# One wait ahead of the first adjacency, two orders changed at the start, and two fillers of identity matmuls removed

## The chip, the cores and the metric

The kernel runs on one NeuronCore of one Trainium2 chip. The metric is the device time of one execution in microseconds (us). The engines have their own instruction queues and run in parallel, tied only by semaphores: TensorE (PE in the profile, its weight loads PEld), VectorE (DVE), ScalarE (ACT), GpSimd (POOL), and SyncE (SP), which here only issues the DMAs.

## The reference

Sixteen graphs of 512 nodes with 128 features go through two blocks, each behind a layer norm and a ReLU and added to its input. The first is three steps of a gated graph network, the second a graph attention.

```python
A = (adj != 0).astype(x.dtype)
h = x
for i in range(3):
    m = jnp.einsum('bnd,de->bne', h, weight[i])
    aggr = jnp.einsum('bst,bsd->btd', A, m)
    h = _gru_cell(aggr, h, w_ih, w_hh, b_ih, b_hh)
# _gru_cell: r, z = sigmoid(i_r + h_r), sigmoid(i_z + h_z)
#            n = tanh(i_n + r * h_n);  (1 - z) * n + z * h
...
h = jnp.maximum(_layernorm(x, axis=-1), 0.0)
x = x + _L0_gnn_ref(h, adj, weight, w_ih, w_hh, b_ih, b_hh)
h = jnp.maximum(_layernorm(x, axis=-1), 0.0)
x = x + _L1_gnn_ref(h, adj, W, a)
```

## The kernel before

The graphs go through a pipeline written out by hand. `f(i, k, s)` means: in iteration i, with ring buffer k, step s of the gated network; graph i enters in iteration i, so iteration i does step 0 of graph i, step 1 of graph i-1, step 2 of graph i-2, and the attention of older ones. There are 20 iterations; those from 4 to 14 are alike, those at the start and at the end are incomplete and each has its own order, written line by line for each engine. Every engine runs its list strictly in that order. Functions return without issuing anything where a graph does not exist, so iteration 0 holds only step 0 of graph 0.

A step is this chain. `neighbours` multiplies the state (in natural layout, split in a high and a low part, `nat_hi` and `nat_lo`) by the adjacency `A_ring` into the bank X, eight matmuls. ACT copies X to `agg_hi`, DVE makes `agg_lo` from the rest. For each of the gates R (reset), Z (update) and the candidate, `from_state` multiplies the state `hT_hi`, `hT_lo` by the recurrent weights and `from_neighbours` the aggregate by the input weights, three matmuls each. R and Z hold the sum of both; the candidate has the two apart, in the banks HN (from the state) and IN (from the neighbours). In the text, R-state is `from_state(..., R)` and R-aggregate is `from_neighbours(..., R)`. ACT then makes `hnb` out of HN (`own_candidate`, L410) and `tr` out of R (`reset_gate`, L420); DVE makes `rv` out of both (`reset`, L811), adds IN (`before_tanh`, L821), ACT takes the tanh (`candidate`, L438), DVE mixes it with the old state (`renew` L837, `new_state` L847) and splits the new state (`state_high`, `state_low`). In iteration 0 ACT's order is L510 to L516: `wi_high(0)`, `neighbours_high`, `wi_high(1)`, `own_candidate`, `reset_gate`, `update_gate`, `candidate`.

Ahead of step 0 of graph 0: SP loads x, the adjacency, then the two blocks of weights. DVE takes the statistics of x; POOL turns them into a scale and an offset with four small operations (`norm_scale`, L257 to L263, the last of them writes `off1`); ACT makes the normed `h0` with them in four operations (`normed`, L364). DVE converts the integer adjacency to `A_ring` (`adjacency`, L763), splits the recurrent weights (`whh_high`, `whh_low`, L705 to L713), and splits `h0` (`natural_high0`, `natural_low0`). PE turns `h0` into X (`turn_input`, L1301), ACT copies that to `hT_hi` and `hT`, and PE folds the layer weights with the input weights (`make_wi`, L1235) and then does `neighbours`.

PE runs matmuls of the identity by itself, whose results nobody reads, in three places: 24 at the very start (`busy`, L1224), 11 before `turn_state(1, 1, 1)`, and 5 before `from_state(17, 1, 2, R)` (`idle`, L1230). `idle` waits for the `hnb` of the step before, since it writes the bank HN. In the trace a fp32 matmul of this kind is two records.

The hole at 18 us that the first `idle` fills is where PE waits for the new state of graph 0: there is no other graph in the pipeline yet. The hole at 421 us is where the pipeline runs empty.

Of the kernel before, what the change touches and what calls it, by code (L numbers as in the profile page):

```python
# [27 lines left out]
P = 128  # L28
# [5 lines left out]

def graph_block(nc, x, adj, inner, outer, out):
    B, _, C, D = x.shape
    N = C * P
    LAYERS = 3
# [4 lines left out]
    def on(i, place):  # L43

        return not isinstance(i, int) or 0 <= i - place < B

    def through(i, s):

        if isinstance(i, int):
            return sum(on(j, t) for j in range(i + 1) for t in (2, 1, 0) if j < i or t >= s)  # L50
        return i * 3 - s

    def before(i, s):
        return through(i, s) - on(i, s) if isinstance(i, int) else i * 3 - s - 1

    def steps_before(i, s):
        return not isinstance(i, int) or before(i, s) > 0
# [15 lines left out]
    with ExitStack() as ctx:  # L73
        def sb(name, shape, dt=F32):
            return ctx.enter_context(nc.sbuf_tensor(name, shape, dt))

        def bank(name):
            return ctx.enter_context(nc.psum_tensor(name, [P, 512], F32))

        def sem(name):  # L80
            return ctx.enter_context(nc.semaphore(name))


        ident = sb("ident", [P, P])
# [69 lines left out]
        X, R, Z, HN, IN = (bank(n) for n in ("X", "R", "Z", "HN", "IN"))  # L154
# [17 lines left out]
        st1_done, mr1_done, off1_done, h0_done = (sem(n) for n in ("st1_done", "mr1_done", "off1_done", "h0_done"))  # L172
# [4 lines left out]
        hnb_done, tr_done, tz_done, gn_done = (sem(n) for n in ("hnb_done", "tr_done", "tz_done", "gn_done"))  # L177
# [524 lines left out]
        def _(dve):  # L702
            def whh_high():
                dve.wait_ge(outer_loaded, 16)
                dve.tensor_scalar(whh_hi[:, 0:2 * D], whhT[:, 0:2 * D], 0.5, None, ALU.mult)  # L705
                dve.tensor_scalar(whh_hi[:, 2 * D:], whhT[:, 2 * D:], 0.25, None, ALU.mult).then_inc(whh_hi_done, 1)

            def whh_low():
                dve.wait_ge(whh_hi_done, 1)
                dve.scalar_tensor_tensor(out=whh_lo[:, 0:2 * D], in0=whhT[:, 0:2 * D], scalar=0.5,  # L710
                                         in1=whh_hi[:, 0:2 * D].bitcast(F32), op0=ALU.mult, op1=ALU.subtract)
                dve.scalar_tensor_tensor(out=whh_lo[:, 2 * D:], in0=whhT[:, 2 * D:], scalar=0.25,
                                         in1=whh_hi[:, 2 * D:].bitcast(F32), op0=ALU.mult, op1=ALU.subtract).then_inc(whh_lo_done, 1)  # L713
# [29 lines left out]
            def x_mean(i, k):  # L743

                if on(i, 0):
                    dve.wait_ge(st1_done, (i + 1) * C)
                    if i > 0:
                        dve.wait_ge(mr1_done, i)
                    for c in range(C):
                        dve.bn_aggr(mv1[:, c], st1[:, c]).then_inc(mv1_done, 1)  # L750

            def natural_low0(i, k):

                if on(i, 0):
                    dve.wait_ge(nat_hi_done[0], i + 1)
                    dve.tensor_tensor(nat_lo[0][:], h0[:], nat_hi[0][:].bitcast(F32),
                                      ALU.subtract).then_inc(nat_lo_done[0], 1)

            def adjacency(i, k):

                if on(i, 0):
                    dve.wait_ge(adj_loaded[i % 2], i // 2 * 16 + 16)
                    dve.tensor_scalar(A_ring[:, k], adj_raw[:, k % 2], 0.0, None, ALU.not_equal).then_inc(A_done, 1)  # L763

# [7 lines left out]
            def natural_high0(i, k):  # L772

                if on(i, 0):
                    dve.wait_ge(h0_done, (i + 1) * C)
                    dve.tensor_copy(nat_hi[0][:], h0[:]).then_inc(nat_hi_done[0], 1)
# [7 lines left out]
            def state_low(i, k, s):  # L784

                if on(i, max(s - 1, 0)):
                    if s == 0:
                        dve.wait_ge(hT0_done, i + 1)
                    dve.wait_ge(hi_done[s], i + 1 - max(s - 1, 0))
                    dve.tensor_tensor(hT_lo[s][:], hT[s][:], hT_hi[s][:].bitcast(F32), ALU.subtract).then_inc(lo_done[s], 1)  # L790
# [142 lines left out]
            def full(i):  # L933
# [15 lines left out]
                before_tanh(i, i % RING, 2)  # L949
                probabilities(i, i % RING, 1)  # L950
                adjacency(i, i % RING)
                state_low(i, i % RING, 0)
                x2_mean(i, i % RING)
# [19 lines left out]
            x_stats(0, 0)  # L973
            x_mean(0, 0)
            adjacency(0, 0)
            whh_high()
            whh_low()
            natural_high0(0, 0)
            natural_low0(0, 0)
            state_low(0, 0, 0)  # L980
            wi_low(0)
            attention_vectors()
# [14 lines left out]
            x_stats(2, 2)  # L997
            wi_low(1)
            adjacency(1, 1)
            x_mean(2, 2)  # L1000
            neighbours_low(1, 1, 1)
# [217 lines left out]
        def _(pe):  # L1219
# [3 lines left out]
                for _ in range(24):  # L1223
                    pe.matmul(IN[:, 0:P], ident[:], ident[:], start=True, stop=True)  # L1224

            def idle(i, s, n):

                pe.wait_ge(hnb_done, before(i, s))
                for _ in range(n):
                    pe.matmul(HN[:, 0:P], ident[:], ident[:], start=True, stop=True)  # L1230

            def make_wi(l):

                pe.wait_ge(inner_loaded, 16)
                pe.matmul((G0, G1, G2)[l][:, 0:3 * D], wlT[:, l * D:(l + 1) * D], wihT, start=True, stop=True).then_inc(wi_made[l], 1)  # L1235
# [6 lines left out]
            def three(acc, w_hi, w_lo, v_hi, v_lo, start, stop):  # L1242


                pe.matmul(acc[:], w_lo, v_hi, start=start, stop=False)  # L1245
                pe.matmul(acc[:], w_hi, v_lo, start=False, stop=False)  # L1246
                return pe.matmul(acc[:], w_hi, v_hi, start=False, stop=stop)  # L1247
# [17 lines left out]
            def from_state(i, k, s, acc):  # L1265

                if on(i, s):
                    j, used = (2, hnb_done) if acc is HN else (0, tr_done) if acc is R else (1, tz_done)
                    pe.wait_ge(lo_done[s], i - (s - 1 if s else -1))
                    pe.wait_ge(hi_done[s], i - (s - 1 if s else -1))  # L1270
                    if not steps_before(i, s):
                        pe.wait_ge(whh_lo_done, 1)
                        if acc is Z:
                            pe.wait_ge(wa_done, 1)
                    if steps_before(i, s):
                        pe.wait_ge(used, before(i, s))
                    cols = slice(j * D, (j + 1) * D)
                    mm = three(acc, whh_hi[:, cols], whh_lo[:, cols], hT_hi[s][:], hT_lo[s][:], True, acc is HN)
                    if acc is HN:
                        mm.then_inc(hn_mm, 1)  # L1280

            def from_neighbours(i, k, s, acc):

                if on(i, s):
                    j, done = (0, r_mm) if acc is R else (1, z_mm) if acc is Z else (2, in_mm)
                    pe.wait_ge(agg_lo_done, through(i, s))
                    if not on(i, s + 1):
                        pe.wait_ge(wi_lo_done[s], 1)
                    if acc is IN and steps_before(i, s):
                        pe.wait_ge(npre_done, before(i, s))  # L1290
                    cols = slice(j * D, (j + 1) * D)
                    three(acc, wi_hi[:, s, cols], wi_lo[:, s, cols], agg_hi[:], agg_lo[:], acc is IN, True).then_inc(done, 1)
# [11 lines left out]
            def turn_state(i, k, s):  # L1304


                if on(i, 1):
                    pe.wait_ge(h_done, through(i - 1, 0) if s == 1 else through(i, 1))
                    pe.wait_ge(agg_lo_done, through(i, 2) if s == 1 else through(i, 0))
                    for c in range(C):  # L1310
                        mm = pe.transpose(X[:, c * P:(c + 1) * P], hT[s][:, c * P:(c + 1) * P], ident[:])  # L1311
                    mm.then_inc(turned[s], 1)
# [127 lines left out]
            neighbours(0, 0, 0)  # L1440
            from_state(0, 0, 0, Z)
            from_state(0, 0, 0, R)
            from_state(0, 0, 0, HN)
            from_neighbours(0, 0, 0, R)
            from_neighbours(0, 0, 0, IN)
            from_neighbours(0, 0, 0, Z)
            make_wi(2)
            idle(1, 1, 11)
            turn_state(1, 1, 1)
            from_state(1, 1, 1, Z)  # L1450
            neighbours(1, 1, 1)
# [132 lines left out]
            project(16, 0, 0, 4)  # L1584
            neighbour_terms(17, 1)
            turn_state(16, 0, 2)
            idle(17, 2, 5)
            from_state(17, 1, 2, R)
            turn_result(17, 1)
            from_state(17, 1, 2, Z)  # L1590
# [69 lines left out]
```

## Time and profile before

| | us |
|---|---|
| median of 3 runs | 462.97 (462.83 to 462.98) |
| the profiled execution's own time | 462.99 |
| its span, first to last instruction | 461.1 |
| PE busy | 449.4 (97%) |
| DVE busy | 423.1 (92%) |
| ACT busy | 352.6 (76%) |
| POOL busy | 159.3 (35%) |
| mean granted TensorE clock | 0.998 of full speed |

Between the span and the time lie 1.9 us that no instruction fills. A row of a timeline has the start, the duration, the engine, the line of the kernel, the operation, the tile written and the tiles read, shapes, and a count; in brackets stands how long the engine was idle before it and what ended that. The next matmul starts ahead of the end of the one before, since they are pipelined. The chain of waits gives, piece by piece in order of time, what the end of the program hung on; "issue" in it is a short time between two instructions that the profile can put down to nothing else.

### The profile page before, as it was taken

The page shows a single profiled execution, that of the slowest core. Times are in us where ns is not written, and L with a number is a line of the kernel's source. Part 1 is how long each engine was busy: PE and PEld are TensorE (multiplying, and loading weights), DVE is VectorE, ACT ScalarE, POOL GpSimd, SP SyncE. Part 2 cuts the span into 40 slices and gives each one's busy share as a digit, 9 for nine tenths or more (in the row PEclk, how much of TensorE's full clock was granted, in tenths as well). Part 3 has the DMA queues.
Part 4 walks back from the last instruction along what each step waited for, and adds up shares of the span by engine and source line. Part 5 has one row for each costly group of instructions (what it writes and reads, how often), then busy time and mean ns, then how long its engine had stood idle before and what let it go on. Part 6 is the DMA issues. An engine that isn't in the chain of part 4 may idle for free.

```text
span 461.1 us, 8208 instructions
## 1 busy us (share of the span) xinstructions
PE 449.4 (97%) x2612; PEld 382.7 (83%) x2612; DVE 423.1 (92%) x1101; ACT 352.6 (76%) x637; POOL 159.3 (35%) x165
## 2 busy tenths in 40 slices
PE   8999999999999999999999999999999999998985
PEld 7778778898888889888898988889898888887675
DVE  4988889999999999999999999999999999989986
ACT  3565767878879787887978788797978879695882
POOL 3233271262533326253332625333252623041110
PEclk9999999999999999999999999999999999999999
DMA  7320020301203030110303021020202100000001
GB/s 313 115 92 1 4 111 2 114 11 50 80 24 114 25 114 15 49 77 24 114 25 114 23 57 60 24 114 25 114 24 54 62 25 0 25 1 24 2 23 48
DMA packets 7675, 26.43 MB, mean 57 GB/s; under 512 B 848, under 2 KB 1360, under 8 KB 5584
## 3 DMA queue, kind: packets, MB, share of 16 engines
q1 hardware_dynamic: 7632, 25.90, 15.5%
q8 instruction: 22, 0.36, 0.3%
q14 instruction: 21, 0.17, 0.1%
HBM read 21.70 MB, written 4.19 MB: 56 GB/s over the span
## 4 chain that ended last, share of the span: by engine, by line
PE 91%; DVE 5%; ACT 1%; issue 1%; POOL 1%; DMA 1%; DVEq 0%
PE X L1261 19%; PE G L1392 10%; PE G L1377 5%; PE Z L1245 5%; PE R L1245 5%; PE R L1246 5%; PE R L1247 5%; PE Z L1247 5%; PE Z L1246 5%; PE X L1311 3%; PE G L1347 3%; PE HN L1247 2%; PE HN L1245 2%; PE HN L1246 2%; PE IN L1245 2%; PE IN L1247 2%
## 5 line engine op out<-in xcount | busy, mean ns | idle before, releaser
L1261 PE MATMUL X<-A_ring,nat_hi 128*128 128x512 f32 x192 | 76.5, 399 | 0.0
L1261 PE MATMUL X<-A_ring,nat_lo 128*128 128x512 f32 x192 | 75.2, 392 | 0.0
L278 POOL TENSOR_TENSOR hT_lo<-hT,hT_hi 128x512 fp32r<-128x512 f32 x19 | 25.1, 1321 | 116.2 <-ACT hT_hi L388 100.4
L1392 PEld LDWEIGHTS G<-hp,probT 128*128 128x128 f32 x480 | 59.0, 192 | 2.1
L1392 PE MATMUL G<-hp,probT 128*128 128x128 f32 x480 | 60.8, 275 | 0.0
L430 ACT ACTIVATE tz<-Z,bias 128x512 f32<-128x512 f32 x48 | 33.1, 691 | 28.4 <-PE Z L1247 27.1
L291 POOL TENSOR_SCALAR ve<-mv 128x4 f32<-128x4 f32 x16 | 8.8, 551 | 125.0 <-DVE mv L870 125.0
L463 ACT ACTIVATE e<-g,nb 128x512 f32<-128x512 f32 x64 | 46.1, 721 | 4.2 <-DVE nb L904 3.4
L464 ACT ACTIVATE e<-g,nb 128x512 f32<-128x512 f32 x64 | 45.5, 710 | 0.0
L911 DVE SCALAR_TENSOR_TENSOR prob<-e 128x512 f32<-128x512 f32 x64 | 42.9, 672 | 0.9 <-ACT e L464 0.7
L1261 PEld LDWEIGHTS X<-A_ring,nat_hi 128*128 128x128 f32 x192 | 36.1, 188 | 8.4 <-DVE nat_lo L796 0.8
L400 ACT CAST agg_hi<-X 128x512 fp32r<-128x512 f32 x48 | 27.9, 580 | 19.8 <-PE X L1261 19.2
L1261 PEld LDWEIGHTS X<-A_ring,nat_lo 128*128 128x128 f32 x192 | 36.1, 188 | 7.4
L802 DVE TENSOR_TENSOR agg_lo<-X,agg_hi 128x512 fp32r<-128x512 f32 x48 | 33.0, 687 | 9.9 <-ACT agg_hi L400 9.7
L470 ACT COPY probT<-G 128x512 f32<-128x512 f32 x60 | 34.9, 582 | 6.8 <-PE G L1377 6.7
L887 DVE CUSTOM_DVE_ANT_0 g<-G,neg_ring 128x512 f32<-128x512 f32 x60 | 37.7, 684 | 0.2 <-PE G L1355 0.2
L438 ACT ACTIVATE gn<-npre,outer_in 128x512 f32<-128x512 f32 x48 | 34.6, 720 | 3.2 <-DVE npre L821 2.9
L1377 PE MATMUL G<-ident,prob 128*128 128x128 f32 x240 | 36.2, 273 | 0.9 <-DVE prob L911 0.8
L837 DVE SCALAR_TENSOR_TENSOR fresh<-tz,gn 128x512 f32<-128x512 f32 x48 | 33.0, 688 | 4.3 <-ACT gn L438 4.1
L410 ACT ACTIVATE hnb<-HN,bias 128x512 f32<-128x512 f32 x48 | 33.0, 688 | 3.2 <-PE HN L1247 3.2
L829 DVE SCALAR_TENSOR_TENSOR kept<-tz,hT 128x512 f32<-128x512 f32 x48 | 33.8, 705 | 1.6 <-ACT tz L430 1.5
L1377 PEld LDWEIGHTS G<-ident,prob 128*128 128x128 f32 x240 | 28.3, 140 | 8.3 <-DVE prob L911 4.4
(149 smaller groups left out, 1247.9 us busy)
## 6 DMA issues: line engine op xcount, KB each, us to landing
adj_raw<-in_adj SPq DMA_DIRECT2D x16, 1024.0 KB, 4.9
x_ring<-in_x SPq DMA_DIRECT2D x16, 256.0 KB, 2.7
out_x<-out_sb SPq DMA_DIRECT2D x8, 256.0 KB, 2.0
out_x<-inner_in SPq DMA_DIRECT2D x7, 256.0 KB, 2.0
inner_in<-in_inner SPq DMA_DIRECT2D x1, 384.0 KB, 6.0
outer_in<-in_outer SPq DMA_DIRECT2D x1, 325.0 KB, 5.5
out_x<-inner_in SPq DMA_DIRECT2D x4, 64.0 KB, 1.9
```

The source lines that it names most:

```text
L438: act.activation(gn[:], npre[:], ACT.Tanh, bias=vecs[:, 2:3]).then_inc(gn_done, 1)
L463: act.activation(e1[:, c % 2], g[:, k % 2, c], ACT.Exp, bias=nb1[:, k % 2, c:c + 1])
L464: act.activation(e2[:, c % 2], g[:, k % 2, c], ACT.Exp, bias=nb2[:, k % 2, c:c + 1], scale=SLOPE).then_inc(exp_done, 1)
L470: act.copy(probT[:, c], G1[:]).then_inc(probT_done, 1)
L887: dve.tensor_tensor_reduce(out=g[:, k % 2, c], in0=(HN if gru_done(i - 1) else G0)[:], in1=neg_ring[:, k, c], scale=1.0, scalar=-3.0e38, o ...
L911: dve.scalar_tensor_tensor(out=prob[:, c], in0=e1[:, c % 2], scalar=1.0, in1=e2[:, c % 2], op0=ALU.mult, op1=ALU.max, accum_out=psums[:, k ...
L1245: pe.matmul(acc[:], w_lo, v_hi, start=start, stop=False)
L1246: pe.matmul(acc[:], w_hi, v_lo, start=False, stop=False)
L1247: return pe.matmul(acc[:], w_hi, v_hi, start=False, stop=stop)
L1261: mm = pe.matmul(X[:], part[s][:, c], A_ring[:, (k - s) % RING, c], start=(c == 0 and part is nat_hi), stop=(c == C - 1 and part is nat_lo))
L1377: mm = pe.transpose(own[:, j * P:(j + 1) * P], prob[:, c, j * P:(j + 1) * P], ident[:])
L1392: mm = pe.matmul(own[:, c * D:(c + 1) * D], probT[:, c, j], hp[:, (k + 3) % RING, j, 0:D], start=(j == 0), stop=(j == C - 1))
```

## The change

DVE's first adjacency conversion waits until POOL has written `off1`. In DVE's list the split of `h0` stands ahead of that of the recurrent weights. On PE, in iteration 0, the aggregate's part of the reset gate stands ahead of the state's part of the candidate. The lists of ACT, POOL and SP are as they were. `idle` and its two calls are gone; `busy` stays.

```diff
             def adjacency(i, k):
                 if on(i, 0):
+                    if i == 0:
+                        dve.wait_ge(off1_done, 1)
                     dve.wait_ge(adj_loaded[i % 2], i // 2 * 16 + 16)
                     dve.tensor_scalar(A_ring[:, k], adj_raw[:, k % 2], 0.0, None, ALU.not_equal).then_inc(A_done, 1)
...
             adjacency(0, 0)
+            natural_high0(0, 0)
+            natural_low0(0, 0)
             whh_high()
             whh_low()
-            natural_high0(0, 0)
-            natural_low0(0, 0)
             state_low(0, 0, 0)
...
-            def idle(i, s, n):
-
-                pe.wait_ge(hnb_done, before(i, s))
-                for _ in range(n):
-                    pe.matmul(HN[:, 0:P], ident[:], ident[:], start=True, stop=True)
-
...
             from_state(0, 0, 0, R)
+            from_neighbours(0, 0, 0, R)
             from_state(0, 0, 0, HN)
-            from_neighbours(0, 0, 0, R)
             from_neighbours(0, 0, 0, IN)
             from_neighbours(0, 0, 0, Z)
             make_wi(2)
-            idle(1, 1, 11)
             turn_state(1, 1, 1)
...
             turn_state(16, 0, 2)
-            idle(17, 2, 5)
             from_state(17, 1, 2, R)
```

## Rows read from the trace of the kernel before

**Rows 1.** The page's part 4: shares of the chain that ended last, by engine
```profile
PE 91%; DVE 5%; ACT 1%; issue 1%; POOL 1%; DMA 1%; DVEq 0%
```

**Rows 2.** The chain of waits, 0 to 45 us: start, us, what
```profile
7.84 1.66 ACT h L364 x4
9.54 0.66 PE X L1301 x4
...
11.61 2.02 PE X L1261 x8
...
22.01 0.50 PE Z L1245
...
22.97 2.02 PE X L1261 x8
```

**Rows 3.** Timeline of POOL: start, us, engine, line, operation, tiles, shapes, count
```profile
6.46 1.35 POOL L263 TENSOR_SCALAR off<-mr 128x4 f32<-128x4 f32 x1
...
18.29 0.24 POOL L263 TENSOR_SCALAR off<-mr 128x4 f32<-128x4 f32 x1
```

**Rows 4.** Timeline of DVE, 6 to 18 us
```profile
6.34 1.23 DVE L763 TENSOR_SCALAR A_ring<-adj_raw 128x2048 fp32r<-128x2048 int32 x1 [1.65 <-DMA adj_raw<-in_adj]
...
8.28 0.28 DVE L712 SCALAR_TENSOR_TENSOR whh_lo<-outer_in,whh_hi 128x128 fp32r<-128x128 f32 x1
9.52 0.43 DVE L776 CAST nat_hi<-h 128x512 fp32r<-128x512 f32 x1 [0.96 <-ACT h L364]
...
9.98 0.69 DVE L756 TENSOR_TENSOR nat_lo<-h,nat_hi 128x512 fp32r<-128x512 f32 x1
11.34 0.69 DVE L790 TENSOR_TENSOR hT_lo<-hT,hT_hi 128x512 fp32r<-128x512 f32 x1 [0.67 <-ACT hT L377]
...
14.66 0.68 DVE L802 TENSOR_TENSOR agg_lo<-X,agg_hi 128x512 fp32r<-128x512 f32 x1
...
17.14 0.69 DVE L811 SCALAR_TENSOR_TENSOR rv<-tr,hnb 128x512 f32<-128x512 f32 x1 [0.41 <-ACT tr L420]
```

**Rows 5.** Timeline of PE, 1 to 21 us
```profile
1.51 7.56 PE L1224 MATMUL IN<-ident 128*128 128x128 f32 x48 [1.51 <-POOL ident L248]
...
15.30 0.39 PE L1247 MATMUL HN<-hT_hi,whh_hi 128*128 128x512 f32 x1
...
17.60 0.81 PE L1235 MATMUL G<-inner_in 128*128 128x384 f32 x2
...
20.82 0.66 PE L1311 MATMUL X<-ident,hT 128*128 128x128 f32 x4
```

**Rows 6.** Timeline of ACT, 15 to 17 us
```profile
15.73 0.69 ACT L410 ACTIVATE hnb<-HN,bias 128x512 f32<-128x512 f32 x1 [1.08 <-PE HN L1247]
16.42 0.69 ACT L420 ACTIVATE tr<-R,bias 128x512 f32<-128x512 f32 x1
```

**Rows 7.** Windows of PE: stretch, length, busy (records) per engine, PEclk, DMA
```profile
440.00:444.00 4.00, 2.23 (x16) 1.61 (x15) 3.95 (x16) 3.87 (x9) 1.22 (x2) 1.00 0.17 66
...
459.55:459.60 0.05, 0.00 (x0) 0.80 0.00 0
```

**Rows 8.** Timeline of PE: three of the opening matmuls' groups, the second hole, the last matmul
```profile
5.30 0.54 PE L1224 MATMUL IN<-ident 128*128 128x128 f32 x2
...
5.51 0.55 PE L1224 MATMUL IN<-ident 128*128 128x128 f32 x3
...
5.67 0.50 PE L1224 MATMUL IN<-ident 128*128 128x128 f32 x3
...
421.12 0.66 PE L1311 MATMUL X<-ident,hT 128*128 128x128 f32 x4
...
423.11 0.50 PE L1245 MATMUL R<-hT_hi,whh_lo 128*128 128x512 f32 x1 [0.22 <-POOL hT_lo L278]
...
456.31 0.28 PE L1392 MATMUL IN<-hp,probT 128*128 128x128 f32 x1
```

**Rows 9.** The waits of PE, longest in total: who for whom, us, times, longest
```profile
PE Z L1331 <- DVE h2n L878: 1.7, 1, 1.7
```

## The prediction

> **What bounds the kernel now.** First the shares of the chain that ended last [rows 1]: 91% of it is PE. From 22 us on PE works nearly without a break, so whatever shifts PE there shifts the end by the same. What can be won or lost lies in the start, where there is one graph in the pipeline and each engine waits for the next. I read the chain of waits for its first 23 us [rows 2], then the timelines of POOL, DVE, PE and ACT over the same stretch [rows 3 to 6], and for the fillers the clock's windows and PE's idle places [rows 7 to 9].
>
> In the chain the reader is to see: POOL's `off1`, ACT's four `h0`, PE's `turn_input` at 9.54, `neighbours` at 11.61, and at 22.01 the first matmul of the next step, Z of graph 0's step 1 [rows 2]. Times below are of this execution; it took 462.99 us, against a median of 462.97, so the difference can be added to either. A measurement of this kernel can tell about 0.2%, 0.93 us, from no change.
>
> **Part 1, the wait ahead of the adjacency.** The same operation on `off` takes 1.35 us at 6.46 and 0.24 at 18.29 [rows 3]. The long one starts 0.12 after DVE's conversion, which runs from 6.34 to 7.57 [rows 4], and ends 0.24 after it: POOL did not work beside the conversion. Without it `off1` is ready at 6.46 + 0.24 = 6.70. ACT's `h0` then runs from 6.73 to 8.39, for 7.84 to 9.50 (1.66, rows 2). That is 1.11 sooner, but PE cannot use all of it. Its opening 24 identity matmuls, which stay, end at 9.07 [rows 5]; a pipelined matmul starts about 0.16 ahead of that (a record is 0.28 long and they follow each other by 0.11, since three of them take 0.50 from 5.67 on, rows 8), so `turn_input` starts at about 8.91 instead of 9.54. **Gain: 0.63 us.** If it has to wait for the full end it is 0.47, and if it then behaves as after an idle time it stays there: bounds 0.45 to 0.65, taken 0.63, since the wait is over by 8.39.
>
> The wait costs DVE 0.39 (6.34 to 6.73). Queued behind it are the two splits. The conversion ends at 7.96, before `h0` is there at 8.39, so it delays nothing; `A_ring` is wanted by `neighbours` at about 11. `nat_hi` and `nat_lo` take 0.43 and 0.69 [rows 4] and run from 8.42 to 9.56. The split of the weights, 0.99 (from 7.57, the conversion's end, to 8.28 + 0.28, rows 4), follows until 10.55. Both are free because the next operation of DVE, `hT_lo` at 11.34, waits for ACT's `hT`, as its row says; that is now 0.63 to 0.67 sooner at about 10.65. That leaves 0.1 us of cover: were the weights' split 0.3 later, it would show as 0.2 in `agg_lo`. So `neighbours` starts at 11.61 - 0.63 = 10.98, and `agg_lo`, the last of DVE's list for this step, moves from 14.66 to 14.66 - 0.69 + 0.02 = about 13.99, done at 14.67.
>
> **Part 2, R-aggregate ahead of HN.** Before, HN's last matmul starts at 15.30 and is done at 15.69 [rows 5]; ACT makes `hnb` at 15.73 and `tr` at 16.42 [rows 6], each 0.69, and DVE's `rv` follows at 17.14 [rows 4]. ACT's list is not changed: it still makes `hnb` first, and `tr` stands behind it. With HN moved behind R-aggregate, two things are later. PE comes to R-aggregate at 14.84 - 0.63 = 14.21 (14.84 is the start of the HN group, 15.30 less two spacings of 0.23; the spacing is (22.97 - 22.01 - 0.50) / 2, rows 2) but must wait for `agg_lo` until 14.67 + 0.03; before, the HN group filled that time. After such a wait three matmuls take 0.96 (22.01 to 22.97, rows 2), and the three of HN three spacings of 0.23, 0.69. HN is done at 14.70 + 0.96 + 0.69 = 16.35. `hnb` runs from 16.38, `tr` from 17.07, `rv` from 17.79 instead of 17.14: **0.65 us later than before**, the gain of part 1 already taken off. Without the swap it would be 0.6 sooner; so the swap costs 1.25 by itself. Bounds of the net: 0.45 (PE takes the group up sooner, as after the 0.66 of an unbroken turn) to 0.9 (part 1 gives 0.45 and `agg_lo` is 0.1 late). IN is done 0.69 after HN and Z 0.69 later, at 17.73, when ACT has just finished `tr` (17.76), so these do not add. From `rv` on all is one chain to Z at 22.01, which becomes 22.66.
>
> **Part 3, the fillers.** They are done before the wait behind them ends (the turn at 20.82 starts as soon as the state is there, rows 5), so taking them away gives back no time: nothing, or a few hundredths. What they hold up is PE's activity. The last work ahead of the first hole, `make_wi(2)`, ended at 17.60 + 0.81 = 18.41 [rows 5]. Before it Z was done at 17.60 - 0.23 + 0.39 = 17.76, after it at 17.73, so it ends at 18.38. The turn moves to 20.82 + 0.65 = 21.47. PE is then idle for 3.09 us, does four short turns, and is idle again until 22.66.
>
> Does the clock fall in that? The trace has three places. After the last matmul, which ended at 456.31 + 0.28 = 456.59, the granted clock fell from 1.00 to its half, 1.2 GHz, within the window that begins at 459.55 [rows 7, 8]: 2.99 us without work were enough. The longest idle time inside the kernel, 1.7 us [rows 9], in a stretch with 2.23 of 4 us busy, left it at 1.00 [rows 7]. The hole of 3.09 us lies just past the first row, and with only a turn behind it. So I take it that the clock falls, at about the time when the next step begins.
>
> The price comes from the start, where the opening matmuls were first slow: 5.30 to 5.51 is 0.21 between two records, from 5.67 on it is 0.11 [rows 8]. So PE was at 1.2 GHz from 1.51 to about 5.6, 4.1 us of unbroken matmuls, and at 2.4 after that. Counted from the turn at 21.47 this reaches 25.6; PE's work from 22.66 on is dense, so 2.9 us of it are at half speed and 1.5 us are lost. Counted from 22.66 it is 4.1 us and 2.1. I take 1.7, nearer to the lower, since the turn counts as work at least in part. **Sum: +0.65 + 1.7 = +2.35, or 462.97 + 2.35 = 465.3 us.** Bounds 464.9 to 466.0.
>
> The second hole, without its filler, is from 421.12 + 0.66 = 421.78 to 423.11 [rows 8], 1.3 us: less than the 1.7 that left the clock up. I cost it at nothing; if the clock falls there it costs up to 1.7, as in the first.
>
> The Trainium skill (TensorE: Matmul & The Clock Gate, section Why this matters for your kernels) advises against idle gaps between bursts of matmuls, because the engine goes back to its lower clock. That speaks against part 3; by it the sum is that with the fall, 465.3, and without it 463.6. This trace has the fall only behind its last matmul.
>
> **Rivals.** (a) *The clock stays up in the first hole.* For it: the only fall in the trace came with no work at all behind the last matmul, while here four turns come at 21.47, and 3.09 against 2.99 is near. Against it: 3.09 is nearer to 2.99 than to 1.7. The time is then parts 1 and 2 alone, 462.97 + 0.65 = 463.6 (463.4 to 463.9): not slower by what can be told. The point from which it decides: the clock still at full speed when Z starts at 22.66. (b) *The swap costs nothing*: `tr` need not wait for HN, or HN comes no later. Then part 1's gain stands alone, 462.35, if the clock stays up. ACT's list speaks against it. (c) *The wait does not shorten POOL*: if `off` takes 1.35 whatever DVE does, `h0` is no sooner, DVE's conversion runs from 7.84 to 9.07, the two splits of `h0` stay where they were, the weights' split then ends at 10.67 + 0.99 = 11.66 and `agg_lo` is 0.34 late. R-aggregate starts at 15.71, HN is done at 17.36, and `rv` starts at 18.80, +1.66: 464.6 before any fall. The 0.24 at 18.29 [rows 3] speaks against it. (d) *The clock falls in the second hole only*: 463.6 + 1.7 = 465.3 at most, less where DVE is the bound there.
>
> **Chances.** Forecast (fall in the first hole) 0.52; (a) 0.36; (b) 0.05; (c) 0.03; (d) 0.04. Slower by over 0.2%, that is above 463.9: forecast, (c), (d) and a sixth of (a), 0.65. Within: the rest of (a) and most of (b), 0.33. Faster by over 0.2% needs under 462.04, more than part 1 can give: 0.02. The range reaches from (a)'s lower part to the upper bound of the forecast: 463.2 to 466.1; outside lie (b) and the tails.
>
> **What the profile after would show.** Part 1: `off` of about 0.24 at 6.46, `A_ring` from about 6.73, `turn_input` at about 8.9. Part 2: an idle time of about 0.5 us ahead of R-aggregate for `agg_lo`, `hnb` at about 16.4 and `tr` right behind it at 17.1. Part 3: a granted clock of 0.5 in windows from about 22 to 26 us, and 0.43 between the matmuls of L1261 there instead of 0.23; if the clock reads 1.00 there, (a) holds. The prediction fails on its largest term if that clock stays up, and on its sign only if the swap also delays `rv` by less than I have it.

## The result, and the profile after

The changed kernel takes 465.62 us in the median of 7 executions (464.81 to 468.49), the kernel before 462.97 in the median of 7 (462.67 to 464.34). The ratio is 1.0051, 95% interval 1.0033 to 1.0069: 0.5% slower. Forecast were 465.3 and slower. The profiled execution took 465.43, its span is 463.6, against 462.99 and 461.1 before.

The three steps of the prediction can be read off the timelines of the first 28 us. First POOL and DVE (start, duration, engine, line, operation, tiles; the lines of the changed kernel are numbered a little differently):

```profile
6.62 0.25 POOL L263 TENSOR_SCALAR off<-mr 128x4 f32<-128x4 f32 x1
```

```profile
6.90 1.23 DVE L765 TENSOR_SCALAR A_ring<-adj_raw 128x2048 fp32r<-128x2048 int32 x1 [2.05 <-POOL off L263]
8.58 0.43 DVE L778 CAST nat_hi<-h 128x512 fp32r<-128x512 f32 x1 [0.46 <-ACT h L364]
...
13.51 1.22 DVE L771 TENSOR_SCALAR neg_ring<-adj_raw 128x2048 bf16<-128x2048 int32 x1
14.63 0.69 DVE L804 TENSOR_TENSOR agg_lo<-X,agg_hi 128x512 fp32r<-128x512 f32 x1
...
18.39 0.69 DVE L813 SCALAR_TENSOR_TENSOR rv<-tr,hnb 128x512 f32<-128x512 f32 x1 [1.67 <-ACT tr L420]
```

The offset takes 0.25 us instead of the 1.35 of [rows 3], and `h0` is there at 8.55 (DVE starts on it at 8.58) instead of 9.50. Yet `agg_lo` stands where it stood, 14.63 for 14.66 [rows 4]. PE's timeline says why:

```profile
1.51 8.22 PE L1226 MATMUL IN<-ident 128*128 128x128 f32 x48 [1.51 <-POOL ident L248]
9.57 0.60 PE L1297 MATMUL X<-ident,h 128*128 128x128 f32 x4
...
15.38 0.51 PE L1241 MATMUL R<-agg_hi,wi_lo 128*128 128x512 f32 x1 [0.40 <-DVE agg_lo L804]
...
16.66 0.39 PE L1243 MATMUL HN<-hT_hi,whh_hi 128*128 128x512 f32 x1
...
18.27 0.81 PE L1231 MATMUL G<-inner_in 128*128 128x384 f32 x2
22.07 0.66 PE L1307 MATMUL X<-ident,hT 128*128 128x128 f32 x4 [2.99 <-DVE hT L849]
23.25 0.50 PE L1241 MATMUL Z<-hT_hi,whh_lo 128*128 128x512 f32 x1 [0.53 <-DVE hT_lo L792]
...
25.57 0.63 PE L1257 MATMUL X<-A_ring,nat_lo 128*128 128x512 f32 x1
...
27.60 0.40 PE L1241 MATMUL R<-hT_hi,whh_lo 128*128 128x512 f32 x1
```

The opening identity matmuls, the same 48 records, take 8.22 us here and 7.56 in [rows 5]; `turn_input` follows them without an idle time, at 9.57 for 9.54. So the whole gain of part 1 is gone in this execution. The swap shows as forecast: PE waits 0.40 for `agg_lo` (which DVE starts only when it has made `neg_ring`, the mask that the attention of graph 0 wants later), HN ends at 17.05, and ACT makes `hnb` and then `tr`:

```profile
17.09 0.69 ACT L410 ACTIVATE hnb<-HN,bias 128x512 f32<-128x512 f32 x1 [2.47 <-PE HN L1243]
17.67 0.68 ACT L420 ACTIVATE tr<-R,bias 128x512 f32<-128x512 f32 x1
```

`rv` starts at 18.39, 1.25 after the 17.14 of [rows 4]. Then the hole: 2.99 us idle, the turn, 0.53 idle, and behind it the windows of PE (stretch, length, busy, granted clock, DMA share, GB/s):

```profile
23.00:24.00 1.00, 0.75 (x3) 1.00 0.00 0
24.00:25.00 1.00, 1.00 (x3) 0.53 0.06 16
25.00:26.00 1.00, 1.00 (x4) 0.50 0.02 8
...
27.00:28.00 1.00, 1.00 (x5) 0.76 0.64 90
```

PE is at 1.2 GHz from about 24.1 to 27.5, and a record of a neighbour matmul is 0.63 us long instead of 0.39. In the chain of waits the eight of them are one piece:

```profile
23.25 0.50 PE Z L1241
...
24.25 3.51 PE X L1257 x8
27.76 0.24 PE R L1241
```

3.51 for 2.02 [rows 2]. Z is 1.24 late and the end of the neighbours 27.76 - (22.97 + 2.02) = 2.77: 1.24 from the wait and the swap together, 1.53 from the clock. At the end of the span 2.5 are left of it.

### The profile page after: what moved, and what is told of

Its sections match the earlier page's. It is cut to its first block, busy times and chain, and to the rows that moved or that the text cites. A ratio compares the mean times of both kernels' runs of the same rounds, so it can differ in the third digit from the quotient of the medians.

```text
span 463.6 us, 8145 instructions
## 1 busy us (share of the span) xinstructions
PE 448.1 (97%) x2580; PEld 380.6 (82%) x2580; DVE 423.3 (91%) x1101; ACT 352.6 (76%) x637; POOL 157.6 (34%) x165
## 4 chain that ended last, share of the span: by engine, by line
PE 90%; DVE 6%; ACT 1%; issue 1%; POOL 0%; DVEq 0%; POOLq 0%; ACTq 0%
PE X L1257 18%; PE G L1388 10%; PE G L1373 5%; PE Z L1241 5%; PE R L1241 5%; PE R L1242 5%; PE Z L1243 5%; PE R L1243 5%; PE Z L1242 4%; PE X L1307 3%; PE G L1343 3%; PE IN L1241 2%; PE HN L1243 2%; PE IN L1243 2%; PE HN L1241 2%; PE HN L1242 2%
## 5 line engine op out<-in xcount | busy, mean ns | idle before, releaser
L1257 PE MATMUL X<-A_ring,nat_hi 128*128 128x512 f32 x192 | 77.5, 404 | 0.0
L813 DVE SCALAR_TENSOR_TENSOR rv<-tr,hnb 128x512 f32<-128x512 f32 x48 | 33.0, 687 | 2.7 <-ACT tr L420 2.5
```

The source lines that it names most:

```text
L1257: mm = pe.matmul(X[:], part[s][:, c], A_ring[:, (k - s) % RING, c], start=(c == 0 and part is nat_hi), stop=(c == C - 1 and part is nat_lo))
```

## The experiments

One thing has to be known first, since it decides how the times are read. Beside each of three sets of experiments the kernel before was timed some 25 to 35 times, and it shows two groups of times, which hardly overlap. They go with the mean granted clock that stands beside each execution: 0.997 and more means no fall inside the kernel (the fall behind the last matmul costs no time), 0.993 to 0.996 one, 0.987 to 0.991 two or more. The 14 profiled executions bear this out: the six at 0.997 and more have no fall inside, the six at 0.993 to 0.996 have one, the two at 0.990 and 0.991 have two. The opening does not show in this mean, since the granted clock reads 1.00 there although the matmuls are slow. I call executions of the first kind undisturbed by the clock, and show for each kernel how many there were. Their share in the kernel before differs from set to set (16 of 35, 7 of 34, 12 of 25), so medians of different sets are compared with care.

| kernel | median us | ratio to before, 95% | clock 0.997 and more: count, us | others, us |
|---|---|---|---|---|
| before, beside e1 to e4 | 463.94 | | 16 of 35, 462.70 to 463.29 | 463.52 to 465.12 |
| before, beside e5, e6, e10, e11 | 464.27 | | 7 of 34, 462.62 to 462.94 | 463.96 to 464.71 |
| before, beside e7, e12 to e14 | 463.35 | | 12 of 25, 462.69 to 463.37 | 463.19 to 464.71 |
| after | 465.62 | 1.0033 to 1.0069 | 0 of 7 | 464.81 to 468.49 |
| e1 no first filler | 464.79 | 1.0010 to 1.0038 | 0 of 12 | 463.92 to 466.14 |
| e2 no second filler | 463.84 | 0.9989 to 1.0026 | 6 of 12, 462.78 to 463.37 | 464.31 to 467.40 |
| e3 swap only | 464.22 | 1.0003 to 1.0031 | 9 of 12, 464.00 to 464.54 | 465.81 to 465.91 |
| e4 wait only | 463.66 | 0.9978 to 1.0011 | 4 of 12, 461.88 to 462.34 | 463.53 to 464.78 |
| e5 three parts, fillers kept | 464.43 | 0.9994 to 1.0023 | 6 of 12, 463.29 to 463.77 | 465.10 to 465.56 |
| e10 no fillers, no swap | 463.72 | 0.9991 to 1.0017 | 0 of 12 | 463.21 to 465.33 |
| e11 third filler | 462.96 | 0.9969 to 0.9989 | 12 of 12, 462.69 to 463.29 | |
| e6 wait, 16 opening | 462.14 | 0.9955 to 0.9983 | 6 of 11, 461.69 to 462.14 | 463.18 to 463.59 |
| e12 wait, 16, third filler | 461.94 | 0.9953 to 0.9979 | 7 of 7, 461.87 to 462.22 | |
| e13 after with third filler | 465.40 | 1.0026 to 1.0054 | 0 of 7 | 465.05 to 466.46 |
| e14 wait, third filler | 462.35 | 0.9959 to 0.9981 | 12 of 12, 461.77 to 463.16 | |
| e7 both swaps, third filler | 463.62 | 0.9995 to 1.0015 | 12 of 12, 462.92 to 463.92 | |

**The parts one by one.** My theory from the profile of the kernel after: the swap costs 1.25, the missing first filler 1.5 by the clock, the missing second nothing, and the wait gains 0 to 0.65, by when the clock rises in the opening. Rivals: the longer hole, not the missing filler, let the clock fall; or the swap is free.

*The first filler.*

```diff
             make_wi(2)
-            idle(1, 1, 11)
             turn_state(1, 1, 1)
```

> The kernel before without the 11 identity matmuls ahead of the turn at 20.8 us, and nothing else. Theory (the clock falls in the hole and is paid in the next step): the granted clock falls some time between 22 and 25 us and stays at 0.5 for about 3.4 us, as in the kernel after; the eight neighbour matmuls behind it take up to 3.5 us instead of 2.0; time +1.5 us, 464.5. The hole is 2.5 us here, 3.6 in the kernel after, so the fall may come in some executions only, and the times then spread from 463.0 to 464.7. Rival (the fall in the kernel after came of the longer hole that the swap made, not of the filler's absence): the clock reads 1.00, time 463.0.

No execution is undisturbed. Those with one fall (0.994 to 0.996) took 463.92 to 464.58, some 1.3 above the undisturbed ones of before; those at 0.990 to 0.991 took 465.00 to 466.14. The profiled one is of these, with a second fall at 445 us, of which more below. Its first hole is 2.41 us (by the same row 2.99 in the kernel after, not 3.6 as I had written) and the clock falls as the turn starts:

```profile
21.06 1.12 PE L1311 MATMUL X<-ident,hT 128*128 128x128 f32 x4 [2.41 <-DVE hT L847]
```

```profile
20.50:21.00 0.50, 0.00 (x0) 1.00 0.00 0
21.00:21.50 0.50, 0.44 (x2) 0.58 0.00 0
...
24.00:24.50 0.50, 0.50 (x2) 0.50 0.00 0
24.50:25.00 0.50, 0.50 (x3) 1.00 0.00 0
```

The rival falls: the shorter hole is enough, and no execution of the twelve is without a fall. The filler is worth its place. The fall is cheaper here than in the kernel after, since the slow stretch begins at 21.1 and takes in the turn and the idle time behind it: from Z to R-state of the next step it is 3.69 us (22.25 to 25.94), against 2.81 in before and 4.35 in after, so 0.9 are lost and not 1.5.

*The second filler.*

```diff
             turn_state(16, 0, 2)
-            idle(17, 2, 5)
             from_state(17, 1, 2, R)
```

> The kernel before without the 5 identity matmuls at 421 us, and nothing else. Theory (a hole of 1.3 us is covered, nothing is on the path): 463.0, within 0.2 us of before, granted clock 1.00 there. Rival (it is one of the causes of the spread of the kernel after): the clock falls at 422 to 425 us in some executions, up to +1.7 us, 464.7.

By the medians there is nothing to tell. The profile tells it: in the profiled execution the clock fell just in this hole, and then not again at 445 us.

```profile
PE R L1245 <- POOL hT_lo L278: 1.3, 1, 1.3
```

```profile
422.00:423.00 1.00, 0.00 (x0) 0.96 0.00 0
423.00:424.00 1.00, 0.88 (x2) 0.50 0.00 0
...
426.00:427.00 1.00, 1.00 (x5) 0.83 0.00 0
```

A hole of 1.3 us is enough for a fall in some executions (this one took 464.31). Six of twelve were undisturbed, a share that lies within what before shows, so how often it happens stays open; the rival is right in kind. With no fall the missing filler costs nothing: 462.78 to 463.37.

*The swap.*

```diff
             from_state(0, 0, 0, R)
+            from_neighbours(0, 0, 0, R)
             from_state(0, 0, 0, HN)
-            from_neighbours(0, 0, 0, R)
```

> The kernel before with the aggregate's part of the reset gate ahead of the state's part of the candidate in iteration 0, and nothing else. Theory (ScalarE makes hnb first, so tr waits behind HN): rv starts 1.25 us later, at 18.4; time +1.25, 464.2; the first hole grows from 2.6 to 3.8 us, and its filler of 11 covers 2.6 of it, so the clock stays up. Rival (PE has slack, the swap is nearly free): 463.0 to 463.3, and then the whole cost of the kernel after is the clock's.

```profile
18.38 0.69 DVE L811 SCALAR_TENSOR_TENSOR rv<-tr,hnb 128x512 f32<-128x512 f32 x1 [1.65 <-ACT tr L420]
```

`rv` at 18.38, 1.24 late; the undisturbed executions took 464.00 to 464.54 against 462.70 to 463.29. The middle ones differ by 1.2: the theory's number. Three of twelve took 465.8 to 465.9. In the profiled one, which is of these, the fall is at neither of the two holes of the change:

```profile
445.00:446.00 1.00, 1.00 (x5) 0.78 0.00 0
446.00:447.00 1.00, 1.00 (x2) 0.50 0.00 0
...
449.00:450.00 1.00, 1.00 (x11) 1.00 0.00 0
```

It comes 1.7 us behind the end of PE's third hole, the 1.7 us ahead of the turn that waits for `h2n` [rows 9], which the change does not touch.

*The wait and DVE's order.*

```diff
                 if on(i, 0):
+                    if i == 0:
+                        dve.wait_ge(off1_done, 1)
                     dve.wait_ge(adj_loaded[i % 2], i // 2 * 16 + 16)
...
+            natural_high0(0, 0)
+            natural_low0(0, 0)
             whh_high()
             whh_low()
-            natural_high0(0, 0)
-            natural_low0(0, 0)
```

> The kernel before with the first adjacency behind the offset, and the two splits of h0 ahead of that of the weights; nothing else. Theory A (my prediction's): turn_input starts at 8.9 instead of 9.5, time -0.6 us, 462.4. Theory B (from the trace of the kernel after, where the opening matmuls ended at 9.73, not 9.07): the gain depends on when the clock rises in the opening matmuls; it rose at 5.6 us in the trace of before and at 7.0 in that of after, and the opening ends at 9.1 or 9.7 with it. Then the gain is anything from 0 to 0.65 from one execution to the next, 462.3 to 463.0 in the runs where before takes 462.97.

The four undisturbed ones took 461.88 to 462.34, 0.9 below before's middle: more than either theory gave. The profiled one is of the other kind, and in it `turn_input` was even later than before:

```profile
8.65 1.39 PE L1226 MATMUL IN<-ident 128*128 128x128 f32 x11
9.88 0.60 PE L1303 MATMUL X<-ident,h 128*128 128x128 f32 x4
```

The opening ended at 10.04. That speaks for theory B, whose bound of 0.65 was too small: it took 9.1 for the earliest end of the opening. In the profile of e10 below, which has the same wait, the opening ends at 8.84 and `turn_input` starts at 8.68, 0.86 ahead of the 9.54 of [rows 2].

**The third hole.** Is it what makes the two groups of the kernel before?

```diff
+            def idle3(n):
+                pe.wait_ge(npre_done, through(17, 2))
+                for _ in range(n):
+                    pe.matmul(IN[:, 0:P], ident[:], ident[:], start=True, stop=True)
...
             turn_prob(18, 2, 0)
+            idle3(7)
             turn_normed(18, 2, 0, 2)
```

> The kernel before with 7 identity matmuls more, into the bank IN, in PE's hole at 440.8 to 442.5 us, ahead of the turn that waits for h2n. Theory (the two groups of times of the kernel before, 462.7 to 463.3 and 463.9 to 465.1, are executions without and with a fall of the clock in this hole, as the profiles of three kernels show it at 445 us): the upper group is gone, all executions at a mean clock of 0.997 or more, median 463.0 against 463.9. Rival (the groups come from something else, as when the clock rises in the opening): two groups as before, median 463.9.

Twelve of twelve undisturbed, 462.69 to 463.29, ratio 0.9979 (0.9969 to 0.9989). The upper group is gone. With it a noise of 1.4 us is gone from a comparison, and so it stands in e7, e12, e13 and e14.

**What the wait gains, without that noise.**

> The wait and DVE's order alone, with the third filler so that the falls at 445 us don't blur the comparison. Theory (the gain hangs on when the clock rises in the 24 opening matmuls): 461.9 to 463.4, spread by up to 1.5 us, where the third filler alone took 462.7 to 463.3; median about 462.6. Rival (the gain is a fixed 0.63): 462.1 to 462.7.

Twelve executions took 461.77 to 463.16, median 462.35, against 462.69 to 463.29, median 462.96, with the third filler alone: 0.6 in the median, as I had forecast for the part, but with a spread of 1.4 where the other has 0.6. The rival's fixed gain falls. The two kernels are of different sets; the middles of the undisturbed executions of before lie 0.1 apart in these (462.85 and 462.96). The profiled execution, of 462.10, is the forecast case: `turn_input` at 8.93 and `agg_lo` at 13.99, where I had 8.91 and 13.99. In before itself the opening can be the bound too: in the profile of e1, which has before's start, `turn_input` comes at 9.78, right behind the opening, when `h0` has been done since 9.48.

**Take the opening's hold away.**

```diff
                 pe.wait_ge(consts, 1)
-                for _ in range(24):
+                for _ in range(16):
                     pe.matmul(IN[:, 0:P], ident[:], ident[:], start=True, stop=True)
```

> The kernel before with the wait and DVE's order, and with 16 opening identity matmuls instead of 24. Theory (the opening holds up what the wait frees): the opening ends by 8.3 us in every execution, turn_input starts at about 8.5 to 8.6 when h0 is done, 1.0 us sooner than before, and executions without a fall take 461.7 to 462.2. Rival (with fewer opening matmuls the clock rises later, and the first real matmuls are slow): no gain, or a loss of up to 1 us.

```profile
1.51 6.65 PE L1226 MATMUL IN<-ident 128*128 128x128 f32 x32 [1.51 <-POOL ident L248]
8.26 0.65 PE L1303 MATMUL X<-ident,h 128*128 128x128 f32 x4
```

The opening is over at 8.16 and `turn_input` starts at 8.26, 1.3 before the 9.54 of [rows 2]. Undisturbed executions took 461.69 to 462.14, ratio of all 0.9969. The rival (slow first real matmuls) is not seen: `turn_input` takes 0.65, for 0.66 before. That the opening, not POOL, sets the start once the wait is in, is shown by this kernel beside the one before it, and without the falls at 445 us by e12 below, which differs from e14 by the 16 alone: 461.87 to 462.22 for 461.77 to 463.16, so the late executions are gone. The 16 without the wait were not run.

**The fillers put back in the kernel after, and the swap taken out of it.**

> The kernel after with both fillers of identity matmuls put back (so: the wait, DVE's order and the swap, no removal). Theory: executions whose mean granted clock is 0.997 or more (no fall inside the kernel) take 463.3 to 464.2, which is before's 462.7 to 463.3 plus 1.25 for the swap, less 0 to 0.9 for the wait; others one fall more, 465 to 465.9. Rival (the fillers' removal was worth nothing and the swap is all): it takes the same as the kernel after, 465.6 in the median.

Undisturbed 463.29 to 463.77: 0.5 above before, which is 1.2 for the swap less 0.7 for the wait. The other six executions have one fall, at 444 in the profiled one. The kernel after is 1.2 slower in the median (another set), so the fillers' removal is about half of its loss, and the rival falls.

> The kernel after without the swap: the wait, DVE's order and both fillers gone. Theory: the swap costs 1.25 by itself, so 464.3 in the median against 465.6; the granted clock still falls in the first hole, which is 2.5 us long here. Rival (the first hole must be as long as the swap makes it for the clock to fall): many executions with a mean clock of 0.998 or more, at 462 to 462.5.

No execution undisturbed; with one fall 463.21 to 463.91, where the wait alone took 462.35 in the median: 1.1 for the first hole. The median is 463.72, 1.9 below that of the kernel after; I had expected 1.3. Where the other 0.6 lies is not shown. In the profiled execution the opening ended early (`turn_input` at 8.68) and the clock fell behind the first hole all the same, at about 22.2:

```profile
22.00:24.00 2.00, 2.00 (x6) 0.55 0.01 4
24.00:26.00 2.00, 2.00 (x6) 0.60 0.34 53
```

**The kernel after with the third filler only.**

> The kernel after with the third filler. Theory: in the first hole the clock falls in every execution, so none has a mean clock over 0.996; the fall at 445 us is gone; 464.8 to 465.5, and higher only where the clock falls in the second hole too. Rival (the third fall was not among those of the kernel after): the same 465.6 in the median as the kernel after.

No execution undisturbed, 465.05 to 465.47 in the four with a clock of 0.996, and 465.40 to 466.46 in the other three. Against the third filler alone (462.96) the median says what the three parts cost together without the falls at 445 us: 2.4. In the profiled one the clock fell twice, the second time behind the second hole, which its filler had covered:

```profile
24.00:26.00 2.00, 2.00 (x6) 0.50 0.02 4
```

```profile
425.00:430.00 5.00, 4.82 (x16) 0.66 0.00 0
```

So the second filler's removal costs in some executions, here and in the kernel without that filler. The median, 465.40, is only 0.2 below 465.62; with seven executions each I can't tell these apart, and the rival about the third fall is not excluded for the kernel after.

**Was it only ScalarE's order?** The swap on PE was made without one on ACT. Here both are made (no wait, all fillers, and the third).

```diff
-            own_candidate(0, 0, 0)
             reset_gate(0, 0, 0)
+            own_candidate(0, 0, 0)
```

> The swap with ScalarE's order changed with it (reset gate ahead of the candidate's copy) and the third filler; no wait, all fillers kept. Theory (with both orders changed, HN's copy is what the chain waits for: HN is done at 17.1, hnb at 17.8, rv starts at 17.8): 0.7 us instead of 1.25 over before's order, 463.7 in the median. Rival (it was only ScalarE's order, and with it the swap gains as it was meant to): under 463.0.

```profile
16.48 0.69 ACT L420 ACTIVATE tr<-R,bias 128x512 f32<-128x512 f32 x1 [1.73 <-PE R L1253]
17.17 0.69 ACT L410 ACTIVATE hnb<-HN,bias 128x512 f32<-128x512 f32 x1
```

```profile
17.96 0.69 DVE L811 SCALAR_TENSOR_TENSOR rv<-tr,hnb 128x512 f32<-128x512 f32 x1 [1.14 <-ACT hnb L410]
```

463.62 against 462.96 with the third filler alone: 0.66 slower, where 0.7 was expected. `rv` needs both, and they now come at 17.17 and 17.86. Half of the swap's cost is ACT's order. The other half is PE's: the HN group had filled the time in which R's aggregate was not there. That it was not there is DVE's order: in the profile of after `agg_hi` is done at 14.23, and `agg_lo` starts at 14.63, behind `neg_ring`. With `agg_lo` ahead of `neg_ring` PE would wait some 0.4 less, by an estimate from these rows; that was not tried.

**A version that beats both.** The wait, DVE's order, 16 opening matmuls, both old fillers and the third; no swap.

> The kernel before with the wait and DVE's order, 16 opening identity matmuls instead of 24, both fillers kept and the third (7 matmuls at 440.8 us) added; no swap. Theory (the gain at the start and the end of the falls at 445 us add up): all executions 461.6 to 462.2, mean clock 0.997 or more, median 461.9. Rival (the third hole moves against the clock when the start is shorter, and the filler no longer covers it): a second group at 463.2 to 463.6 as without the third filler.

461.94 in the median, all seven from 461.87 to 462.22; ratio 0.9966 (0.9953 to 0.9979). In the profile `turn_input` waits for ACT again, not for the opening:

```profile
8.43 0.66 PE L1309 MATMUL X<-ident,h 128*128 128x128 f32 x4 [0.82 <-ACT h L364]
```

## Why the prediction was right, and where it was not

**The first hole, the largest term: right.** Forecast were a fall and 1.7 us. Of the four kernels without the filler (after, e1, e10, e13) no execution was undisturbed, and the profiled one of each has the fall behind that hole. From Z to the next R-state it cost 1.5 in the profiles of after and e10, 1.4 in e13, 0.9 in e1; between groups of executions it was 1.1 to 1.3 without the swap, and 1.8 with it (the one-fall executions of e13 against the undisturbed of e5). The way to the 1.7 was off in two places that nearly cancel. The slow time was taken as 4.1 us, from the opening, and counted from the turn or from Z; it was 3.4 us and began at 24.1, two microseconds behind the turn, so that all of it fell on dense work. The comparison 3.09 against 2.99 that carried the choice was weak support, too: a hole of 2.41 was enough.

**The swap: right.** By itself it was put at 1.25; the profile has 1.25 at `rv`, and the kernel with the swap alone is 1.2 slower. It rested on two things: the order of ACT's list, which the change left as it was, and PE's wait for `agg_lo`. e7 shows that each is half of it.

**The wait: the size failed in the profiled execution, 0.02 instead of 0.63.** The failed step is "its opening 24 identity matmuls, which stay, end at 9.07". That was one execution, in which the clock rose at 5.6 us, as the spacing of the records shows. In the profile of after the spacing changes at 7.0:

```profile
6.79 0.60 PE L1226 MATMUL IN<-ident 128*128 128x128 f32 x3
7.00 0.39 PE L1226 MATMUL IN<-ident 128*128 128x128 f32 x2
```

The records start 0.21 apart up to 7.00 and 0.11 behind it (two in 0.39, each 0.28 long), and the last ends at 9.73. In the median of executions (e14 against e11) the term was nearly what I had put, 0.6. POOL's side was right, 0.25 for 0.24, and with it the cause: the offset waits while DVE converts. The Trainium skill (SBUF — State Buffer, section Who interferes with whom) says that GpSimd and VectorE share a pair of ports, and that in VectorE's two-port modes whichever of the two came first holds the pair to the end of its instruction. The 1.35 beside the conversion and the 0.25 ahead of it agree with that; which mode the conversion ran in no profile shows.

**The second hole: wrong.** "1.3 us: less than the 1.7 that left the clock up" took one execution for a rule. In before itself the clock falls in more than half of the executions (59 of 94), and the third filler, which fills those 1.7 us, took these falls away; the trace shown was one of those without. The 1.3 us hole let the clock fall in the profiled executions of two kernels. It was kept as a rival at 0.04, which was too little.

**The sum.** In the profile of after 1.24 up to Z, the wait and the swap together, and 1.53 for the clock make 2.77, and 2.5 arrive at the end of the span: PE's Z at 420.19 for 417.58 is 2.61 late, its last matmul (done at 459.24 for 456.59) 2.65, and the rest is gone behind that; which waits took it up I did not trace. That the median lay 0.3 from the forecast is partly luck: in this profile part 1 gave nothing, 0.6 too little, while the clock cost 0.2 less than I had put and the way to the end took off 0.3.

**What was missing altogether:** the two groups of times of the kernel before. Its three executions shown were all from the lower one. An interval of 0.15 us over three looked like a quiet kernel. It bears on the result too: of the seven executions of before beside the changed kernel five are of the lower group, while the median of the 94 timed later is 464.2. Against that one the loss is 1.4 us and not 2.65, so the 0.5% depends on which executions were drawn; the 2.4 of e13 against e11, in both of which the third filler keeps those falls away, is the firmer figure.

## What to carry to other kernels

Ask of an order that is changed on one engine what the consumers' lists say: an operation moved ahead gains nothing while its reader stands behind the reader of what was moved back. A filler of TensorE is measured by the executions' mean granted clock and not by the median alone; where the times come in two groups, look for a hole in which the clock falls in some of them, and fill it before comparing anything else. And a filler ahead of real work can itself be the bound: when what it covers becomes shorter, shorten it too.

## What the runs showed of the hardware

The time at which the clock rises in an opening of matmuls differs between executions of nearly the same code: 5.6 us in the profile of before, 7.0 in that of after, read from the spacing of the matmuls (0.21, then 0.11), since the granted clock reads 1.00 all along. Once fallen inside the kernel it stayed low for about 3.4 us, whether PE was busy or not: 24.1 to 27.5 in after, 21.1 to 24.5 without the first filler, 422.9 to 426.3 without the second, 445.6 to 449.0 with the swap alone. What one fall costs is what of PE's work lies in that stretch, 0.9 to 1.5 us at the start. Holes of 2.4 to 3.0 us at the start did it in all executions, of 1.7 and 1.3 near the end in some. The fall came between the hole itself (422.9, in the hole of 421.8 to 423.1) and some 2 us behind its end (24.1, for a hole that ended at 22.1). The Trainium skill (TensorE: Matmul & The Clock Gate, section Why this matters for your kernels) warns of idle gaps between bursts of matmuls, since they bring the lower clock back; these runs agree, with single gaps of 2.4, 1.7 and 1.3 us.
